# A GpSimd share in the weighing of a graph layer's edge stage, and a shorter hand-over of its softmax steps

### What does this kernel compute?

```python
xn = _layernorm(x, ln1_g, ln1_b)                      # 6250 nodes, D = 256
q = (xn @ Wq + bq).reshape(n, H, DH)                  # H = 8 heads, DH = 32
k = (xn @ Wk + bk).reshape(n, H, DH)
v = (xn @ Wv + bv).reshape(n, H, DH)
src, dst = (edge_index[0], edge_index[1])             # 100000 edges, sorted by dst
ep = ef @ We + be
scores = jnp.einsum('ehd,ehd->eh', q[dst], k[src] + ep[:, None, :]) * scale
scores = scores * ew[:, None]
m = jax.ops.segment_max(scores, dst, num_segments=n)
ex = jnp.exp(scores - m[dst])
s = jax.ops.segment_sum(ex, dst, num_segments=n)
attn = ex / s[dst]
out = jax.ops.segment_sum(attn[:, :, None] * v[src], dst, num_segments=n)
x = x + alpha * (out.reshape(n, D) @ Wo + bo)
xn = _layernorm(x, ln2_g, ln2_b)
x = x + beta * (jax.nn.gelu(xn @ W1 + b1, approximate=False) @ W2 + b2)
```

### Which lines change?

GpSimd multiplies slot 3 of each group by its terms, nine groups behind its gathers; VectorE keeps slot 1, and ScalarE slots 0 and 2. TensorE's summations wait for all three. The flag sums of a step, which were found by two matmuls and copied with the line ends, are stored in a table before the edge stage and loaded from it once a step, two loads in the queue of SyncE. ScalarE copies the carries and the fade ahead of weighing slot 2, and TensorE spreads them ahead of the edge projection and the second summation. In the last group of a step VectorE multiplies by the queries after the fade. The parts of the diff that only declare the table, its semaphores and its initial values are left out here.

```diff
+POOL_LAG = 9
...
-        def walk(eng, group):
+        def walk(eng, group, drain=ADD_LAG):
...
+            for way in range(2):
+                sp.dma_start(sum_table[way].rearrange("(m p) -> p m", p=P), sums_out[:, :, way],
+                             allow_slow_non_contiguous=True).then_inc(s_tables_out, 16)
...
-                hold(sp, (s_below, step_of(it, c) - ROUND + 1), (s_ends, step_of(it, c) - ROUND + 1))
+                hold(sp, (s_below, step_of(it, c) - ROUND + 1))
...
+            def load_flag_sums(it, c):
+
+                hold(sp, (s_link_b, step_of(it, c)))
+                for way in range(2):
+                    sp.dma_start(link[0:1, 1, way, :, 1:SLOTS + 1],
+                                 sum_table[way:way + 1, ds(step_of(it, c) * SLOTS, SLOTS)].unsqueeze(1)
+                                 .to_broadcast([1, H, SLOTS])).then_inc(s_fs, 16)
...
                 load_features(it, c)
                 if c % GROUPS == 0:
                     load_flags(it, c)
+                if c % GROUPS == 2:
+                    load_flag_sums(it, c)
...
-            walk(pool, group)
+            def weigh_slot(it, c, a):
+
+                if not live(it, c):
+                    return
+                hold(pool, (s_in[c % RING], visits(it, c, RING) * 16 * GROUP), (s_ex, step_of(it, c) + 1))
+                pool.tensor_tensor(values(c, a)[:, 0], values(c, a)[:, 0],
+                                   terms(c)[:, a, :].unsqueeze(2).to_broadcast([P, H, DH + 1]), ALU.mult)\
+                    .then_inc(s_wp, 1)
+
+            def gather_and_weigh(it, c):
+                group(it, c)
+                weigh_slot(it, c - POOL_LAG, 3)
+
+            walk(pool, gather_and_weigh, POOL_LAG)
...
-                for way in range(2):
-                    mv(link[0:1, :, way, :, 1:SLOTS + 1],
-                       bank(5).rearrange("p (k w j h) -> p k w h j", k=2, w=2, h=H)[0:1, :, way, :, :])\
-                        .then_inc(s_link, 1)
+                mv(link[0:1, 0, :, :, 1:SLOTS + 1],
+                   bank(5, 2 * P).rearrange("p (w j h) -> p w h j", w=2, h=H)[0:1]).then_inc(s_link, 1)
...
                     place_onehots(it, c - HOT_LAG)
-                    weigh_slot(it, c - WEIGH_LAG, 2)
                     if chain:
                         carries_in_a_row(it, c - GROUPS)
                         place_carries(it, c - GROUPS)
+                    weigh_slot(it, c - WEIGH_LAG, 2)
                     return
...
-                weigh_slot(it, c - WEIGH_LAG, 2)
                 if g == 2 and chain:
                     place_fade(it, c - GROUPS)
+                weigh_slot(it, c - WEIGH_LAG, 2)
...
                 need(pe, s_wa, (number(it, c) + 1) * WEIGHED_BY_SCALAR)
+                need(pe, s_wp, number(it, c) + 1)
...
-                for k, column in enumerate((ahead[:, P - 1:P], reach[:, 0:1], flag_sum(c, 0), flag_sum(c, 1))):
+                for k, column in enumerate((ahead[:, P - 1:P], reach[:, 0:1])):
...
                 sum_item(it, c - SUM_LAG, 0)
-                project_edges(it, c + 2)
-                sum_item(it, c - SUM_LAG, 1)
                 if g == 0 and chain:
                     spread_carries(it, first)
                 if g == 2 and chain:
                     spread_fade(it, first)
+                project_edges(it, c + 2)
+                sum_item(it, c - SUM_LAG, 1)
...
-                need(dve, s_link, 2 * (step_of(it, c) + 1))
+                need(dve, s_link, step_of(it, c) + 1)
+                need(dve, s_fs, 32 * (step_of(it, c) + 1))
...
-                v.tensor_tensor(values(c, 1, 2), values(c, 1, 2),
-                                terms(c)[:, 1::2, :].unsqueeze(3).to_broadcast([P, GROUP // 2, H, DH + 1]),
+                v.tensor_tensor(values(c, 1, GROUP), values(c, 1, GROUP),
+                                terms(c)[:, 1:2, :].unsqueeze(3).to_broadcast([P, 1, H, DH + 1]),
                                 ALU.mult).then_inc(s_wv, 1)
...
-                times_queries(it, c)
+                if g != 3:
+                    times_queries(it, c)
...
                     fade_sums(it, a)
+                if g == 3:
+                    times_queries(it, c)
                 add_item(it, a, 0)
```

More of the change, by code:

```diff
@@ L58, in graph_layer @@
     NEDGE = BLOCKS - 1
-    FLAGS = 4 * P + 4
+    FLAGS = 4 * P
     LINK = SLOTS + 2
@@ L119, in graph_layer @@
         valid, at = carve(r_tmp, at, (CCH, P), fp32)
-        flag_sums_out, _ = carve(r_tmp, at, (CCH, FLAGS // 2), fp32)
+        sums_out, at = carve(r_tmp, at, (CCH, 2), fp32)
         flags_out, at = carve(r_tmp, at, (CCH, FLAGS), bf16)
@@ L136, in graph_layer @@
         scaled, at = carve(r_tmp, at, (SLOTS, H), fp32)
-        flag_sums, _ = carve(r_tmp, at, (ROUND, FLAGS // 2), fp32)
         flags, at = carve(r_tmp, at, (ROUND, FLAGS), bf16)
@@ L219, in graph_layer @@
         flag_table = nc.dram_tensor("flag_table", (WIDE, FLAGS), bf16).ap()
+        sum_table = nc.dram_tensor("sum_table", (2, WIDE), fp32).ap()
         rel_table = nc.dram_tensor("rel_table", (WIDE, P), bf16).ap()
@@ L272, in graph_layer @@
         s_fl = [sem(f"flags_loaded{i}") for i in range(ROUND)]
+        s_fs = sem("flag_sums_loaded")
         s_hotT = sem("onehotT_ready")
@@ L305, in graph_layer @@
         s_wa = sem("v_weighed_by_scalar")
+        s_wp = sem("v_weighed_by_gpsimd")
         s_y = sem("item_summed")
@@ L404, in walk @@
                     group(it, c)
-            for c in range(BODY + ADD_LAG):
+            for c in range(BODY + drain):
                 group(STEPS // ROUND - 1, c)
@@ L442, in flag_line @@
             return flags[:, c // GROUPS % ROUND, i * P:(i + 1) * P]
-        def flag_sum(c, i):
-            return flag_sums[:, c // GROUPS % ROUND, 2 * P + i:2 * P + i + 1]
         block = ctx.enter_context(nc.Block())
@@ L492, in _ @@
                 sp.wait_ge(s_kv_out[u], 16 * PAIRS)
-            sp.wait_ge(s_tables_out, 32)
+            sp.wait_ge(s_tables_out, 64)
             gate(sp, 0)
@@ L984, in group @@
                 one = (s_hot32, number(it, c - HOT_LAG))
-                free = ((s_link, 2 * step), (s_ex, step), one, (s_keep, step))[g] if chain else one
+                free = ((s_link, step), (s_ex, step), one, (s_keep, step))[g] if chain else one
                 transpose_onehots(it, c - HOT_LAG, free)
                 sum_item(it, c - SUM_LAG, 0)
-                project_edges(it, c + 2)
-                sum_item(it, c - SUM_LAG, 1)
                 if g == 0 and chain:
@@ L1192, in slot_tables @@
                     step(last)
-                    v.tensor_copy(flag_sums_out[:, :, 2 * P:2 * P + 1], flags_out[:, :, 3 * P - 1:3 * P])
-                    v.tensor_copy(flag_sums_out[:, :, 2 * P + 1:2 * P + 2], flags_out[:, :, 3 * P:3 * P + 1])\
+                    v.tensor_copy(sums_out[:, :, 0:1], flags_out[:, :, 3 * P - 1:3 * P])
+                    v.tensor_copy(sums_out[:, :, 1:2], flags_out[:, :, 3 * P:3 * P + 1])\
                         .then_inc(s_tables, 1)
@@ L1363, in group @@
                     next_index(it, c + 2 * GROUPS)
-            step(v.memset(link[0:1, 0], -BIG))
-            step(v.memset(link[0:1, 1], 0.0))
+            v.memset(link[0:1, 0], -BIG)
+            v.memset(link[0:1, 1, :, :, 0:LINK:LINK - 1], 0.0).then_inc(s_step, 1)
+            steps[0] += 1
+            dve.wait_ge(s_step, steps[0])
             v.memset(link[0:1, 1, 0, :, 0], -BIG)
```

### Where does the old version spend its time?

The page is one execution under the profiler, slowest core; times in us unless marked ns, Lnnn a source line. Parts: engine busy times, 40 slices in busy tenths (PEclk is TensorE's granted clock), DMA queues, the critical chain, the costliest instruction groups (busy, mean ns, idle before and its releaser), DMA issues. The chain is left out here.

```text
span 2259.9 us, 44032 instructions
## 1 busy us (share of the span) xinstructions
PE 1804.9 (80%) x9688; PEld 1353.2 (60%) x9689; DVE 1713.0 (76%) x3223; ACT 1234.6 (55%) x4736; POOL 1073.0 (47%) x1138
## 2 busy tenths in 40 slices
PE   4887677777777787777877777777777679999998
PEld 2444555555555565555655555555555468888887
DVE  4664788878878888788887887878898556656664
ACT  2554366666666666566665665656666613323322
POOL 5444755555545555555554654645555012222221
PEclk9999798989989889899898997979999879999999
DMA  5113876766767667677675776767777100010010
GB/s 181 75 76 128 265 204 188 205 177 197 200 179 199 186 189 201 175 201 201 173 202 167 203 204 170 201 172 204 200 216 198 51 26 28 28 37 28 28 37 23
DMA packets 206889, 340.12 MB, mean 151 GB/s; under 512 B 29376, under 2 KB 143296, under 8 KB 206736
## 3 DMA queue, kind: packets, MB, share of 16 engines
q0 software_dynamic: 70960, 235.73, 36.4%
q1 hardware_dynamic: 135776, 102.96, 15.8%
HBM read 317.56 MB, written 21.02 MB: 150 GB/s over the span
## 5 line engine op out<-in xcount | busy, mean ns | idle before, releaser
L627 POOL DMA_INDIRECT sb_r_ring<-kv_table,sb_index x880 | 869.5, 988 | 667.8 <-PE ps L925 371.2
L673 ACT ACTIVATE sb_r_ring<-sb_r_ring,sb_r_tmp 128x33 f32<-128x33 f32 x3520 | 781.5, 310 | 0.1
L925 PE MATMUL ps<-sb_r_ring,sb_r_tmp 128*128 128x264 f32 x1760 | 551.5, 441 | 55.8 <-DVE sb_r_q L1332 47.7
L673 ACT ACTIVATE sb_r_tmp<-ps 128x512 f32<-128x512 bf16 (+3 forms) x440 | 191.4, 447 | 492.2 <-PE ps L901 248.2
L889 PE MATMUL ps<-sb_r_q,sb_r_tmp 128*128 x2640 | 382.2, 301 | 39.4 <-issue 26.5
L925 PEld LDWEIGHTS ps<-sb_r_ring,sb_r_tmp 128*128 128x128 f32 x1760 | 338.0, 213 | 112.8 <-DVE sb_r_q L1332 48.2
L889 PEld LDWEIGHTS ps<-sb_r_q,sb_r_tmp 128*128 128x128 bf16 x2640 | 265.9, 105 | 120.0 <-issue 63.1
L1246 DVE TENSOR_TENSOR sb_r_ring<-sb_r_ring,ps 128x1024 f32<-128x1024 f32 x220 | 266.8, 1213 | 33.9 <-issue 17.7
L1236 DVE TENSOR_TENSOR sb_r_ring<-sb_r_ring,ps 128x1024 f32<-128x1024 f32 x220 | 266.9, 1213 | 9.1 <-DMA sb_r_ring<-kv_table,sb_index 8.6
L1254 DVE TENSOR_REDUCE sb_r_tmp<-sb_r_ring 128x32 f32<-128x1024 f32 x220 | 266.1, 1210 | 0.0
L816 ACT ACTIVATE sb_r_ring<-ps,sb_cols 128x256 f32<-128x256 f32 x200 | 94.9, 475 | 307.9 <-PE ps L1034 307.9
(11 more groups left out here) (141 smaller groups left out, 1884.9 us busy)
## 6 DMA issues: line engine op xcount, KB each, us to landing
sb_r_tmp<-rel_table SPq DMA_DIRECT2D x220, 128.0 KB, 3.5
sb_r_tmp<-in_ef SPq DMA_DIRECT2D x440, 64.0 KB
sb_r_ring<-kv_table,sb_index POOLq DMA_INDIRECT x880, 3.8
kv_table<-sb_r_ring SPq DMA_DIRECT2D x50, 260.0 KB, 2.1
sb_r_tmp<-flag_table SPq DMA_DIRECT2D x55, 129.0 KB, 5.0
sb_r_ring<-in_x SPq DMA_DIRECT2D x5, 1280.0 KB, 12.7
sb_r_ring<-in_x SPq DMA_DIRECT2D x25, 256.0 KB, 2.7
out<-sb_r_ring SPq DMA_DIRECT2D x25, 256.0 KB, 2.2
```

What stands on the lines that cost most here:

```text
L627: pool.indirect_dma_start(out=ring[:, c % RING, a, :], out_offset=None, in_=kv_table, in_offset=bass.IndirectOffsetOnAxis(ap=index[:, c // ...
L673: return nc.scalar.activation(out, in_, ACT.Copy, **kw)
L925: last = mm(bank(6 + i, ROW), hot32[:, c % 2, a, :], ring[:, c % RING, a, D:KV], start=(half == 0), stop=(half == HALVES - 1))
```

### How fast was the old version?

| | before |
|---|---|
| time, median of 3 runs (lowest to highest) | 2257.65 us (2256.01 to 2264.34) |
| profiled execution, its time | 2262.05 us |
| its span in the profile | 2259.9 us |
| busy in the span: TensorE, VectorE, ScalarE, GpSimd | 80%, 76%, 55%, 47% |
| busy in 400 to 1600 us: TensorE, VectorE, ScalarE, GpSimd | 922.93, 1005.20, 764.37, 666.83 us |
| granted TensorE clock, 400 to 1600 us | 0.89 |

### Did it help?

Run time went up by 13.8%.

The changed kernel takes 2571.91 us (2568.99 to 2572.37, 4 runs) against 2258.09 us before (2256.01 to 2264.34, 4 runs): 1.138 times as long, with a 95% interval of 1.136 to 1.141. That is 314 us more. In the window 400 to 1600 us of the two traces the kernel before ran 168 groups, the changed one 141, so a group takes 8.5 us instead of 7.1.

What follows compares the result with a forecast made beforehand. A closed loop through GpSimd was taken to bound the edge stage: 8.0 us a group, 32.1 us a step, 3.5 us more than before, about 193 us over 55 steps; forecast 2450 us, range 2330 to 2530 us.

Steps and rivals of the forecast that it cites:

- The prediction's main step: Edge stage: gather, weighing and first summation wait on one another through GpSimd, so a group takes at least 8.0 us; slower 0.87.
- a turn of this loop: Edge stage, GpSimd and TensorE: summation, gathers, weighing and waking TensorE make 8.0 us a group, 32.1 us a step.
- The summation: TensorE's first summation of a group in the edge stage, taken to last 1.15 us.
- to wake TensorE: Start of TensorE's summation after GpSimd's weighing, estimated at 0.3 us a group.
- The four gathers with their gaps: GpSimd's four gathers of a group: 4 x (0.99 + 0.27) = 5.1 us, a gap behind each.
- the shorter chain: ScalarE copies carries earlier, two line-end matmuls and one copy go; VectorE now loses 2.1 us a step waiting for carries.
- VectorE's lighter weighing: VectorE weighs 264 columns instead of 528 in each group, saving some 0.27 of 0.70 us.
- The two savings together: VectorE's shorter wait for carries and smaller weighing in the edge stage: 2 to 3 us a step.
- The smaller risk: The queue loading one-hot rows and edge features stops for the flag sums of the step before; no size given.
- nothing waited for a gather until ten groups later: GpSimd's gathers before the change could lag and catch up, unneeded until ten groups later; no size given.
- The way to the other side: GpSimd keeps up with a turn under 6.5 us, the saved 2 us a step give about 2150 us; faster 0.08.

### Why the time rose, and why the prediction had the cause but not the size

The prediction's main step was right, and it is the main cause of the outcome: the change closes a loop through GpSimd. A group's summation on TensorE frees its ring buffer for the gather of the group ten later; behind that gather GpSimd, in program order, weighed a slot of the group nine before the gathered one, which is the next to be summed; and its summation waited for that weighing. One turn of the loop, from one weighing to the next, therefore holds one group. With the weighing eight groups behind and nothing else changed the kernel took 2140 us instead of 2572; so 432 us hang on that one position. In the changed kernel TensorE idled 264 us of the 1200 us from 400 to 1600 us until GpSimd's product ended, and with the weighing one group sooner that wait was gone. With one more product ahead of each weighing the kernel took 2788 us, though GpSimd stood idle for over 4 us of each turn. The loop is longer than the data ask for: the slot that GpSimd weighs belongs to the second of a group's two summations, yet the first one waits for it too. What a wait in the second alone would give was not tried.

The prediction put a turn of this loop at 8.0 us and the time at 2450 us; the turn was 8.5 us, and the time lay 122 us higher and outside its range. The mis-sized term is the turn, and within it the summation and what the gathers wait for:

- The summation was taken at 1.15 us, from one row at the full clock. In the changed kernel the first summation of a group took 1.50 us on the mean of the window: of 138 groups in whose rows its four passes stand together, 88 took 1.15 us, and in 49 the clock was at its lower level and it took 2.1 us. Behind the former the first gather came after 2.21 us of idle time, behind the latter after 3.15 us, 2.55 us over all turns, against 2.27 us by the forecast (1.15, 0.82 to the gather and 0.3 to wake TensorE). Most of this could have been read beforehand: in the kernel before the mean was already 1.38 us, and 43 of 168 first summations took over 1.7 us, among them the one in the row below this list. That is 0.23 of the 0.35 us missing. The rest came with the loop: the granted clock was 0.79 with it closed and 0.74 with one more product in its turn, where the summation took 1.69 us; with the loop open it was 0.89, as in the kernel before, and the summation took 1.19 us. So a longer turn went with a lower clock, and a lower clock lengthens the turn; that the waiting itself lowers it is argued from these runs, and none held the clock fixed. The other parts held: 0.80 to 0.82 us from the summation to the gather at either clock level, and 0.24 us to wake TensorE, for which the forecast named no row.
- The second summation was left out. The last two gathers of a group wait for it, and the change moved it behind the spreading of the carries and the fade and the edge projection. That was 0.77 us of idle time before the third gather, 0.3 us of it the usual gap. With the two summations side by side this arm was gone, but the time fell only by 39.5 us of the 100 us it would be alone, since most came back ahead of the first gather.
- The four gathers with their gaps were put too high, at 5.1 us: the forecast counted a gap behind each of the four, but the weighing follows the fourth within 0.02 us, and a gather took 965 and not 993 ns. Without the second arm's wait they took 4.8 us. This hid part of the error.
- In all, 220 turns of 0.48 us more are some 105 us of the 122 us. Another 8 us lie ahead of the edge stage, whose first gather starts at 224.49 us instead of 216.46: the forecast put nothing for storing the table. The remaining 9 us were not followed up.

```profile
1025.24 2.08 PE L925 MATMUL ps<-sb_r_ring,sb_r_tmp 128*128 128x264 f32 x4
```

The forecast said that what the shorter chain and VectorE's lighter weighing save becomes idle time in the loop. For the chain this was right: VectorE waited 2.5 us a group and not 1.2. The lighter weighing saved nothing that lasted: it fell from 0.70 to 0.43 us as forecast, but VectorE's other instructions grew by as much, so that it was busy 6.0 us a group in both kernels (848 us for 141 groups, 1005 us for 168). The two savings together were put at 2 to 3 us a step. With the weighing left on VectorE the reorder and the table alone brought the kernel to 2071 us, 186 us or 3.4 us a step, and VectorE's wait for the carries went from 2.1 to 0.1 us a step: this gain was undervalued. The smaller risk that the forecast named, the load queue stopping for the flag sums, does not show: those loads are in the kernel of 2071 us. The forecast also said that before the change nothing waited for a gather until ten groups later. In that trace VectorE adds the edge projection to a group's keys 12.5 us behind its last gather on the mean, less than two groups, but in the window it never had to wait for one, so nothing hung on it.

The way to the other side was put as a turn under 6.5 us and about 2150 us. With the loop opened by one group the kernel took 2140 us: a price that came out for the wrong condition, for the turn need not be shorter if it spans two groups. The price was luck as well: the reorder and the table gained 186 us and not 110, and GpSimd's share took 69 us of it back.

One part of the loss was not in the forecast: with the loop open, the kernel with GpSimd's share is still 69 us slower than the one without it. VectorE lost more to GpSimd's weighing than the smaller product saved it: in the window it was busy 1113 us for 182 groups with it and 1142 us for 194 without, 6.1 and 5.9 us a group. Over 220 groups that is an estimated 50 us; that it makes up most of the 69 us was only argued from these rows.

### What carries over to other kernels?

When work is moved onto an engine that also fetches, follow one buffer slot around: who frees it, what stands behind the fetch in that engine's program order, and who waits for it. If the ring has N slots and the engine works N-1 groups behind its fetches (here ten and nine), the whole turn falls within one group, however idle the engine looks; one group nearer, and the same turn spans two. Price such a turn with the mean over many turns and not with one row at the full clock, and look for every wait inside it, the second summation's too.

### What did the runs show of the hardware?

VectorE's instructions grew longer where they met GpSimd's product. In the changed kernel:

```profile
1001.93 0.45 DVE L1287 TENSOR_TENSOR sb_r_tmp<-sb_r_tmp,sb_ews_item 128x128 f32<-128x128 f32 x1
1002.21 0.64 POOL L649 TENSOR_TENSOR sb_r_ring<-sb_r_ring,sb_r_tmp 128x264 f32<-128x264 f32 x1
1002.30 0.71 DVE L1252 TENSOR_SCALAR sb_r_tmp<-sb_r_tmp,sb_bcol 128x512 bf16<-128x512 bf16 x1
...
1018.72 0.34 DVE L1252 TENSOR_SCALAR sb_r_tmp<-sb_r_tmp,sb_bcol 128x512 bf16<-128x512 bf16 x1
```

The comparison L1252 took 0.71 us behind the start of GpSimd's product, and 0.34 us elsewhere; of 141 in the window, the 68 that overlapped a product took 0.62 us on the mean, the other 73 took 0.35 us. The larger effect stands in the kernel with the loop open, first fence, against the one without GpSimd's weighing, second fence (groups by line and shape, 400 to 1600 us; the scans in one partition, the scans in all 128, the scaling of the scores):

```profile
L1188 DVE TENSOR_TENSOR_SCAN sb_r_tmp<-sb_r_tmp 1x144 f32<-1x144 f32 x92 | 67.3, 767 | 0.0
...
L1188 DVE TENSOR_TENSOR_SCAN sb_r_tmp<-sb_r_tmp 128x128 f32<-128x128 bf16 x92 | 42.4, 461 | 1.6
...
L1287 DVE TENSOR_TENSOR sb_r_tmp<-sb_r_tmp,sb_ews_item 128x128 f32<-128x128 f32 x46 | 33.0, 717 | 5.9 <-DVE sb_r_tmp L1278 0.6
```

```profile
L1187 DVE TENSOR_TENSOR_SCAN sb_r_tmp<-sb_r_tmp 128x128 f32<-128x128 bf16 x98 | 41.3, 421 | 2.8 <-ACT sb_r_tmp L698 1.1
L1187 DVE TENSOR_TENSOR_SCAN sb_r_tmp<-sb_r_tmp 1x144 f32<-1x144 f32 x98 | 38.6, 429 | 0.6 <-ACT sb_r_tmp L698 0.6
...
L1286 DVE TENSOR_TENSOR sb_r_tmp<-sb_r_tmp,sb_ews_item 128x128 f32<-128x128 f32 x49 | 14.6, 298 | 6.0 <-DVE sb_r_tmp L1277 0.2
```

The scans in one partition took 767 instead of 429 ns, the scaling 717 instead of 298 ns. The scans in all partitions took 461 instead of 421 ns; only 14 of these 92 met a product, and those took 699 ns, while 69 of the 92 in one partition met one. In the changed kernel against the one before, the comparison grew from 352 to 477 ns (once a group), the scans in one partition from 432 to 680 ns (twice a step) and the scaling from 292 to 425 ns (once a step): 0.28 us a group, as much as VectorE's smaller weighing saved. The Trainium skill, "SBUF — State Buffer", section "Who interferes with whom", says that VectorE and GpSimd share a pair of ports, that a VectorE instruction with two SBUF inputs contends with a GpSimd one that reads SBUF, and that the order of issue decides which of the two is blocked. The rows agree that they contend: the scans and the scaling have two inputs in SBUF, the comparison is of the kind (`tensor_scalar`) for which the section allows such a conflict as well, and the head sums (L1278), with one input and of a kind that it says never contends, kept their 1.21 us whether they overlapped a product or not. That the later one is blocked they do not show: of the 35 scalings in the changed kernel's window 32 started ahead of the product that they met, by 0.26 us on the mean, and still took 0.43 us. How long one of them is stopped no run here measured by itself.

The Trainium skill, "GPSIMD Engine Reference", section "Performance versus the Vector engine", gives about twice VectorE's time for an addition of two inputs with 2048 elements. Here a product of 128x264 took 0.67 us on GpSimd and 0.43 us on VectorE, 1.6 times. The loop did not need that: it would have closed with VectorE's time too, 0.24 us a turn shorter, an estimate from these two durations.
